# Second feed-forward layer in three single passes for 4 of 12 blocks of groups 1 to 7, router scores by products, new order

### What does this kernel compute?

```python
x = x + rec(layernorm(x))          # s = tanh(s A^T + u_t); s = g_t s + (1 - g_t) inp_t; 64 steps
x = x + mlstm(layernorm(x), ctx)   # per head: C = (q k^T) * exp(logD - max); h = C v / normaliser
xf = layernorm(x).reshape(-1, 128)
top1 = argmax(softmax(xf @ gate_w.T))                 # 2 experts
masked = xf[None] * one_hot(top1).T[:, :, None]
h = relu(einsum('end,edh->enh', masked, w1) + b1)     # hidden 512
routed = (einsum('enh,ehd->end', h, w2) + b2).sum(0)
shared = relu(xf @ sw1 + sb1) @ sw2 + sb2
x = x + routed + shared
```

### What was edited?

Blocks 2, 5, 8 and 11 of groups 1 to 7 take their second layer in three fp32r passes (28 blocks): ScalarE copies hid to a high part, GpSimd subtracts to form the rest, and the weights are split once. The other 68 blocks are as before. The router's score difference is now a product of TensorE (three passes, with a 128 x 128 matrix whose columns all hold the router's difference, so that every partition gets the score), and VectorE masks the already transposed high part and rest with it, in two instructions; the per-token reductions, the transposes of the masked activations, their copy and rest are gone. Half of the head copies (q_heads1) move from VectorE to ScalarE. The buffer inp lies where hid_hi and others lie later. All slots are new; there are 27 fillers in place of 31.

The diff, cut to its core (the slots of most operations, the new semaphores and the once-only split of the router's matrix are left out):

```diff
+SPLIT_VEC = ()
+SPLIT_GPS = (2, 5, 8, 11)
+SPLIT = tuple(sorted(SPLIT_VEC + SPLIT_GPS))
+NSP = len(SPLIT)
...
-    "fill": (393, 194, 280, 336, 491, 244, 131, 139, 425, 290, 220, 285, 217, 368, 145, 31, 436, 319, 398, 271,
-        276, 273, 304, 283, 17, 96, 20, 365, 26, 29, 188),
...
+    "fill": (879, 280, 27, 258, 235, 19, 350, 420, 379, 293, 16, 251, 213, 407, 208, 277, 33, 219, 1091, 309, 411,
+        403, 380, 1183, 416, 171, 20),
...
+    "hid_hi": (597, 613, 632, 661, 697, 723, 743, 760, 795, 820, 840, 859, 892, 927, 944, 962, 994, 1018, 1040,
+        1054, 1073, 1098, 1118, 1129, 1145, 1156, 1167, 1179),
+    "lo_gps": (601, 617, 634, 665, 700, 727, 747, 765, 798, 824, 841, 862, 896, 931, 947, 965, 1003, 1023, 1043,
+        1056, 1076, 1102, 1120, 1131, 1147, 1158, 1169, 1182),
+    "w2_hi": (106, 173, 368, 547),
+    "w2_lo": (335, 561, 576, 580),
...
-        inp = sb("inp", [P, S, NB])
...
+            inp = early.enter_context(nc.sbuf_tensor("inp", [P, S, NB], F32))
...
+                for j in at("w2_lo", n):
+                    r, k, w = split_runs()[j]
+                    pool.wait_ge(w2_hi_ready, j + 1)
+                    pool.tensor_tensor(w2_lo[:, r:r + w, :], w2_sb[:, k:k + w, :], w2_hi[:, r:r + w, :].bitcast(F32),
+                                       ALU.subtract).then_inc(w2_lo_ready, 1)
...
+                for j in at("lo_gps", n):
+                    g, k = 1 + j // len(SPLIT_GPS), SPLIT_GPS[j % len(SPLIT_GPS)]
+                    i = split_index(g, k)
+                    pool.wait_ge(hid_hi_ready, i + 1)
+                    pool.tensor_tensor(hid_lo[:, i % 3, :], hid[:, (NK * g + k) % 3, :], hid_hi[:, i % 3, :].bitcast(F32),
+                                       ALU.subtract).then_inc(lo_gps_ready, 1)
...
+                for i in at("hid_hi", n):
+
+                    g, k = 1 + i // NSP, SPLIT[i % NSP]
+                    act.wait_ge(hid_ready, NK * g + k + 1)
+                    if i == 0:
+                        act.wait_ge(w_ready, (NC - 1) * CT + 1)
+                    if i >= 3:
+                        before = NK * (1 + (i - 3) // NSP) + SPLIT[(i - 3) % NSP]
+                        act.wait_ge(l2_done, before + 1)
+                    act.activation(hid_hi[:, i % 3, :], hid[:, (NK * g + k) % 3, :], ACT.Copy).then_inc(hid_hi_ready, 1)
...
-                for g in at("e1_out", n):
-                    act.wait_ge(e1_t_done, g + 1)
-                    if g >= 1:
-                        act.wait_ge(l1_done, NK * g)
-                    act.activation(x3_hi[:, 2, :], ps_mix[:], ACT.Copy).then_inc(e1_t_ready, 1)
...
+                for g in at("q_heads1", n):
+
+                    act.wait_ge(q_t_ready, g + 1)
+                    if g == 0:
+                        act.wait_ge(pool_zero, 7)
+                    else:
+                        act.wait_ge(qk_done, g)
+                    for h in range(NH // 2, NH):
+                        r = slice(DH * h, DH * h + DH)
+                        last = act.activation(q_heads[r, :, h, :], q_t[r], ACT.Copy)
+                    last.then_inc(q_heads_ready[1], 1)
...
-                pe.wait_ge(hid_ready, n + 1)
+                first, last = k == 0, k == NK - 1
                 if k == 0 and g >= 1:
                     pe.wait_ge(y_t_ready, g)
                 if g == 0 and k % NHC == 0 and k <= NHC:
                     pe.wait_ge(w2_loaded[k // NHC], 16)
-                pe.matmul(ps_l2[:], w2_sb[:, k, :], hid[:, n % 3, :], start=(k == 0), stop=(k == NK - 1)).then_inc(l2_done, 1)
+                if g >= 1 and k in SPLIT:
+                    i = split_index(g, k)
+                    if i == 0:
+                        pe.wait_ge(w2_lo_ready, len(split_runs()))
+                    pe.wait_ge(hid_hi_ready, i + 1)
+                    pe.matmul(ps_l2[:], w2_hi[:, i % NSP, :], hid_hi[:, i % 3, :], start=first, stop=False)
+                    pe.matmul(ps_l2[:], w2_lo[:, i % NSP, :], hid_hi[:, i % 3, :], start=False, stop=False)
+                    if k in SPLIT_VEC:
+                        pe.wait_ge(lo_vec_ready, split_count(SPLIT_VEC, g, k))
+                    else:
+                        pe.wait_ge(lo_gps_ready, split_count(SPLIT_GPS, g, k))
+                    pe.matmul(ps_l2[:], w2_hi[:, i % NSP, :], hid_lo[:, i % 3, :], start=False, stop=last).then_inc(l2_done, 1)
+                else:
+                    pe.wait_ge(hid_ready, n + 1)
+                    pe.matmul(ps_l2[:], w2_sb[:, k, :], hid[:, n % 3, :], start=first, stop=last).then_inc(l2_done, 1)
...
-                for g in at("e1_turn", n):
-                    mix_free("e1_turn", g)
-                    pe.wait_ge(x3_e1_ready, g + 1)
-                    transposes(ps_mix, x3_e1).then_inc(e1_t_done, 1)
+                for _ in at("rd_turn", n):
+                    mix_free("rd_turn", 0)
+                    pe.wait_ge(rows_b_ready, 1)
+                    pe.transpose(ps_mix[:, 0:P], route_diff[:], ident[:]).then_inc(rd_turned, 1)
+                for g in at("route", n):
+                    mix_free("route", g)
+                    pe.wait_ge(x3_lo_ready, g + 1)
+                    pe.matmul(ps_mix[:], route_hi[:], x3_hi[:, 0, :], start=True, stop=False)
+                    pe.matmul(ps_mix[:], route_hi[:], x3_lo[:, 0, :], start=False, stop=False)
+                    pe.matmul(ps_mix[:], route_lo[:], x3_hi[:, 0, :], start=False, stop=True).then_inc(route_done, 1)
...
-                for g in at("e1_rest", n):
-                    dve.wait_ge(e1_t_ready, g + 1)
-                    dve.tensor_tensor(x3_lo[:, 2, :], ps_mix[:], x3_hi[:, 2, :].bitcast(F32), ALU.subtract).then_inc(e1_lo_ready, 1)
...
+                for k in range(2):
+                    for g in at(f"e1_{k}", n):
+
+                        dve.wait_ge(route_done, g + 1)
+                        if g >= 1:
+                            dve.wait_ge(l1_done, NK * g)
+                        part = (x3_hi, x3_lo)[k]
+                        last = dve.scalar_tensor_tensor(part[:, 2, :], ps_mix[:], 0.0, part[:, 0, :].bitcast(F32), ALU.is_gt, ALU.mult)
+                        if k == 1:
+                            last.then_inc(e1_ready, 1)
...
-                for g in at("route", n):
-
-                    dve.wait_ge(x3_ready, g + 1)
-                    if g == 0:
-                        dve.wait_ge(rows_b_ready, 1)
-                    else:
-                        dve.wait_ge(e1_t_done, g)
-                    for m in range(NTL):
-                        last = dve.tensor_tensor_reduce(x3_e1[:, m, :], x3[:, m, :], route_diff[:], 1.0, 0.0, ALU.mult, ALU.add,
-                                                        route[:, m:m + 1])
-                        then(last)
-                    settle()
-                    then(dve.tensor_scalar(pick[:], route[:], 0.0, None, ALU.is_gt))
-                    settle()
-                    dve.tensor_tensor(x3_e1[:], x3[:], pick[:].unsqueeze(2).to_broadcast([P, NTL, D]), ALU.mult).then_inc(x3_e1_ready, 1)
```

More of the change, by code:

```diff
@@ L29 @@
 NP1 = NC // 2
+SPLIT_VEC = ()
+SPLIT_GPS = (2, 5, 8, 11)
+SPLIT = tuple(sorted(SPLIT_VEC + SPLIT_GPS))
+NSP = len(SPLIT)
 PLAN = {
[L32 to L46, removed]
[3 rows of a table removed]
-    "base_a": (None, 68, 118, 169, 235, 323, 405, 540),
@@ L67 @@
[L67 to L73, removed]
[3 rows of a table removed]
-    "h_n": (347, 465, 581, 695, 781, 865, 950, 1044),
-    "h_square": (351, 468, 585, 698, 785, 878, 958, 1046),
@@ L113 @@
[L113 to L134, removed]
-        643),
@@ L148 @@
-    "gates_out": (269, 359, 479, 593, 705, 793, 889, 985),
-    "states1": (223, 262, 402, 525, 648, 668, 760, 852),
-    "states0": (196, 254, 300, 429, 548, 661, 756, 848),
-    "h_u": (358, 480, 591, 703, 795, 883, 967, 1052),
+    "load_chunk": (None, None, 9, 35, 63, 93, 151, 228),
+    "prep_stats0": (None, 13, 30, 53, 100, 125, 181, 259),
+    "prep_stats1": (None, 15, 32, 55, 103, 149, 196, 268),
+    "prep_aggr": (None, 18, 36, 60, 109, 153, 242, 270),
+    "prep_rstd": (None, 22, 38, 64, 112, 157, 250, 272),
@@ new lines @@
+    "prep_norm0": (None, 24, 48, 72, 127, 176, 261, 284),
+    "prep_norm1": (None, 26, 49, 81, 137, 218, 263, 290),
+    "prep_turn": (None, 31, 57, 89, 146, 225, 279, 347),
+    "prep_xt": (None, 34, 65, 97, 150, 227, 283, 354),
+    "prep_inp0": (None, 41, 69, 111, 160, 238, 308, 370),
+    "prep_inp1": (None, 43, 71, 115, 162, 241, 318, 372),
+    "prep_inp_out": (None, 47, 76, 123, 175, 244, 338, 390),
+    "prep_gate0": (None, 51, 83, 133, 187, 255, 343, 400),
+    "prep_gate1": (None, 54, 86, 139, 189, 271, 346, 405),
@@ new lines @@
+    "prep_gate_out": (None, 59, 108, 144, 215, 281, 349, 419),
[3 rows of a table added]
+    "base_a": (None, 74, 128, 178, 229, 323, 378, 494),
+    "residual_base": (10, 167, 336, 535, 543, 732, 864, 868),
+    "out_product": (226, 295, 434, 540, 667, 769, 863, 963),
[7 rows of a table added]
```

(169 more changed lines are left out.)

30 lines of the change are left out of this document (1 added, 29 removed), and 76 rows, old and new, of the table PLAN.

### What did one profiled run look like?

One profiled execution on the slowest core, in us unless ns is written; L12 is line 12 of the kernel. 1 busy time (PEld: TensorE's weight loads), 2 busy tenths in 40 slices (PEclk: granted clock), 3 DMA queues, 4 the chain that ended last, 5 costly groups with the idle time before them and its releaser, 6 DMA issues.

```text
span 322.5 us, 6479 instructions
## 1 busy us (share of the span) xinstructions
PE 302.7 (94%) x2247; PEld 218.3 (68%) x2247; DVE 213.5 (66%) x677; ACT 161.8 (50%) x346; POOL 110.5 (34%) x137
## 2 busy tenths in 40 slices
PE   1989999999899999999999999999999999999993
PEld 1768886887788766776766576667666665666651
DVE  2255454586878879688788978888769794454001
ACT  2445554464475474466466344544644454454540
POOL 3832536508033604331653345154341312310300
PEclk9999999999799999999999999999999999999998
DMA  4733210612012004102021200040020003100002
GB/s 120 240 106 101 77 55 2 163 36 68 2 49 53 0 4 99 32 3 61 7 74 28 67 0 3 13 120 14 21 68 0 0 4 98 36 0 2 0 0 65
DMA packets 24001, 15.24 MB, mean 47 GB/s; under 512 B 2569, under 2 KB 21538, under 8 KB 23970
## 3 DMA queue, kind: packets, MB, share of 16 engines
q1 hardware_dynamic: 23394, 14.58, 17.0%
q10 hardware_dynamic: 576, 0.26, 0.3%
HBM read 12.67 MB, written 2.16 MB: 46 GB/s over the span
## 4 chain that ended last, share of the span: by engine, by line
PE 80%; DVE 8%; issue 3%; ACT 3%; POOL 1%; SPq 1%; DMA 1%; DVEq 0%; POOLq 0%; ACTq 0%
PE ps_l L959 24%; PE ps_l L948 7%; PE ps_l L950 6%; PE ps_l L949 6%; PE ps_att L1066 5%; PE ps_pre L863 4%; PE ps_mix L784 4%; PE ps_mix L975 4%; DVE q_nat L1115 3%; PE ps_att L1078 2%; PE ps_mix L1042 2%; PE ps_l L815 2%; PE ps_mix L1014 2%; PE ps_pre L854 2%; PE ps_l L828 2%
## 5 line engine op out<-in xcount | busy, mean ns | idle before, releaser
L959 PE MATMUL ps_l<-hid,w_sb 128*128 128x512 f32 x192 | 93.0, 595 | 0.0
L715 ACT ACTIVATE hid<-ps_l,bias_cols 128x512 f32<-128x512 f32 x96 | 65.3, 687 | 55.1 <-PE ps_l L950 46.9
L948 PE MATMUL ps_l<-x_hi,w_hi 128*128 128x512 f32 x96 | 53.9, 561 | 0.0
L959 PEld LDWEIGHTS ps_l<-hid,w_sb 128*128 128x128 f32 x192 | 34.5, 189 | 20.5 <-issue 14.1
L950 PE MATMUL ps_l<-x_hi,w_lo 128*128 128x512 f32 x96 | 37.8, 394 | 0.0
L949 PE MATMUL ps_l<-x_lo,w_hi 128*128 128x512 f32 x96 | 37.6, 392 | 0.0
L630 ACT ACTIVATE ps_pre<-ps_pre 128x64 f32<-128x64 f32 x62 | 13.0, 209 | 37.8 <-PE ps_pre L863 37.8
L1141 DVE SCALAR_TENSOR_TENSOR neg_tg<-neg_tg,ps_pre 128x64 f32<-128x64 f32 x62 | 13.4, 216 | 26.6 <-ACT ps_pre L630 26.3
L863 PEld LDWEIGHTS ps_pre<-neg_tg,a_neg 128*128 128x128 f32 x122 | 21.2, 193 | 10.8 <-DVE neg_tg L1141 6.2
L505 POOL TENSOR_TENSOR s_t<-c,neg_tg 128x384 f32<-128x384 f32 (+1 forms) x16 | 17.8, 1120 | 31.3 <-PE ps_mix L1014 22.5
L585 POOL TENSOR_TENSOR decay<-causal,a_cols 128x1024 f32<-128x1024 f32 x8 | 15.4, 1924 | 36.1 <-ACT a_cols L758 36.1
(11 more groups left out here) (186 smaller groups left out, 580.0 us busy)
## 6 DMA issues: line engine op xcount, KB each, us to landing
arg<-row_scratch SPq DMA_DIRECT2D x16, 256.0 KB, 4.0
ctx_nat<-in_ctx SPq DMA_DIRECT2D x8, 256.0 KB, 3.7
x_g<-in_x SPq DMA_DIRECT2D x32, 64.0 KB, 2.2
out_x<-x SPq DMA_DIRECT2D x32, 64.0 KB, 1.8
x_tb<-in_x SPq DMA_DIRECT2D x14, 128.0 KB, 2.9
w_sb<-in_L_ffn_w SPq DMA_DIRECT2D x1, 512.0 KB, 6.2
w_nat<-in_L_ffn_w SPq DMA_DIRECT2D x1, 512.0 KB, 7.4
row_scratch<-nm_rows SPq DMA_DIRECT2D x32, 2.0 KB
```

Of the source, the lines that this page charges most:

```text
L715: act.activation(hid[:, m % 3, :], ps_l1[k % 2][:], ACT.Relu, bias=bias_cols[:, k:k + 1]).then_inc(hid_ready, 1)
L948: pe.matmul(ps_l1[k % 2][:], w1_hi[:, e, col:col + P], x3_hi[:, e, :], start=True, stop=False)
L959: pe.matmul(ps_l2[:], w2_sb[:, k, :], hid[:, n % 3, :], start=(k == 0), stop=(k == NK - 1)).then_inc(l2_done, 1)
```

### How fast was the old version?

| what | before |
|---|---|
| median time of 3 runs | 323.65 us (323.44 to 326.69) |
| profiled execution, time and span | 324.29 us, span 322.5 us |
| TensorE busy | 302.7 us (94%), 2247 products |
| VectorE busy | 213.5 us (66%) |
| ScalarE busy | 161.8 us (50%) |
| GpSimd busy | 110.5 us (34%) |
| chain that ended last | TensorE 80%, VectorE 8%, issue 3%, ScalarE 3%, GpSimd 1% |
| TensorE busy from 0 to 10 us, and from 310 to 322.5 us | 3.3 us, 7.3 us |
| TensorE busy from 10 to 310 us | 292.1 us |
| relu of one block on ScalarE (96 in all) | 687 ns |
| granted clock of TensorE, mean | 0.991 |

### What was expected?

TensorE was taken to bound the kernel nearly everywhere, busy 302.7 of 322.5 us. Split -4.4, router +2.4, fillers -1.7 and the end +0.8 summed to -2.9 us, giving 320.8 us, range 316.5 to 325.5.

### What happened to the run time?

New time over old: 1.0108, so slower.

The changed kernel took 327.3 us (median of 9 runs, 326.5 to 328.59) against 323.65 us before (323.04 to 326.69): ratio 1.0108, 95% interval 1.0086 to 1.0131. The profiled execution took 327.6 us, span 325.7 us.

A forecast was written before the change was run, and what follows sets the result against it.

The forecast's parts named there:

- 4.4 us had been forecast: Second layer: splitting a block into three passes saves TensorE 0.16 us, 4.4 us over 28 blocks.
- 2.4 us had been forecast: Router: three passes of 0.70 us replace four transposes, +0.3 us a group, 2.4 us over eight groups.
- at the end ... I add 0.8 us: Last block, a split one: copy of 0.7 us and rest of 1.3 us behind its relu, partly covered; +0.8 us.
- the other side of the range: TensorE stands for late split operands, some 0.35 us at each of 28 blocks: 330.5 us; chance 0.19 slower by over 1%.
- four fewer filler products ... give back 1.7 us: TensorE: four fewer fillers, at 0.43 us by their half-size columns, take 1.7 us off the time.
- VectorE's relief: VectorE loses about 20 us net, easing waits for normalised queries; little gain, as TensorE idles only some 8 us.

### Why was the prediction wrong?

**The outcome and its cause.** The forecast was 320.8 us and a range up to 325.5; the kernel took 327.3 us, 1.1% slower than before. The main cause is the router's move from VectorE to products on TensorE. The part that was to pay for it, the second layer of 28 blocks split in three passes, gave back almost nothing. The router's products, put alone into the old kernel with its order kept, made the kernel 1.0097 times as slow (1.0065 to 1.013), 3.1 of the 3.5 us that the ratios give; the interval is 2.1 to 4.2 us. With half of the head copies on ScalarE as well it was 1.0121, with the new order and fillers 1.0133, and with the split on top, the whole change, 1.0108. Of these steps only the first is clear of the intervals; the head copies (+0.8 us), the order (+0.4 us) and the split (-0.8 us) are each smaller than what the runs resolve. The steps are priced in this sequence; another sequence could share them out otherwise.

**Right: the pace of the work.** A split block takes 0.69 us in the chain against 0.86 us, and an account that charges every product with its usual time gives 4.9 us of TensorE work saved on 28 blocks; 4.4 us had been forecast. The score products cost 2.1 us more work than the transposes; 2.4 us had been forecast, and the measured cost of the router, 2.1 to 4.2 us, holds that too.

**Wrong: "at the end ... I add 0.8 us".** The prediction charged the longer path to a split operand only once, at the last block. It had seen that a split operand comes about 3 us after its first-layer block, and kept that for the other side of the range. In fact the side work cost about as much as the split saves: with copies and rests made but the products left in float32 the kernel took 333.75 us, without copies and rests 328.1 us. That is 5.65 us, or 0.2 us a split block, in place of 0.8 us once. With the copies alone it took 330.3 us, so most of it lies with the rests on GpSimd. Where it lands is seen when the traces of these kernels are set beside each other. The copies push relus back, most where ScalarE is busy without a gap for 9 us, three loads of activation tables of 1.28 us among its work: TensorE stood 0.76 us for one relu with the copies alone, and under 0.1 us before the same product without them. The rests cost in two ways. TensorE waited 1.5 us for rests directly, in four waits, 0.3 us of it at the last block, the only place that the prediction had charged. And work behind a rest in GpSimd's order came late: a residual sum followed a rest of 1.23 us near 220 us, and TensorE's waits for the normalised queries rose from 0.5 to 1.2 us. A reciprocal root of the layer norm also started 2.65 us late behind a rest, but TensorE's wait for the rows normalised with it is 2.8 us with the rests and without them, and with four roots moved ahead of the rests it stayed at 2.7 us while the kernel became 2.6 us slower. So the late roots are not the cause. About 1 us of the 5.65 arises before the first instruction of the split and stays open.

**Wrong: "four fewer filler products ... give back 1.7 us".** A filler product has no use but to fill a wait of TensorE, so to count its time as a gain supposes that no wait is left in its place. With the same parts in them, the new order with 27 fillers took 1.0133 of before and the old order with 31 took 1.0121: order and fillers together gave nothing back. What each of the two did alone no run shows.

**Wrong in its use: VectorE's relief.** The prediction said that little could come of some 20 us off VectorE, and that was so. Only 10.3 us came off in the whole change (14.9 us without the split), and with the router alone moved the waits for the normalised queries grew from 2.6 to 3.4 us although VectorE was busy 14.6 us less. But then the router's products are a plain loss in the old order: work added to the engine that sets the time in exchange for time on one that does not.

**The sum again.** Forecast: -4.4 and +0.8 for the split, +2.4 for the router, -1.7 for the fillers, -2.9 us. Measured by the steps: split -0.8, router +3.1, fillers and order together +0.4, head copies +0.8, which is +3.5 us. The largest misses are the split's side work (2.8 us) and the fillers and order (2.1 us).

**Also wrong on the way.** When the traces of before and after had been compared, the theory was that the split's side work had made the kernel slower. Without the split it was 328.1 us, no faster, and the theory fell: the side work explains why a saving of 4.9 us did not show, not why the time rose.

**What stays open.** Whether the router in the old order costs more than the 2.1 us of work that it adds is not settled: 2.1 us is the lower end of the interval of the measured 3.1 us, and the one trace shows 1.3 us more of standing, spread out. Putting the router back on VectorE in the new order took 334.88 us, against 328.1 us with the products. An order made around one placement of the work can punish the other: there the products are the better choice, although in the old order they were the loss. The relation of the head copies to the order is not separated further.

### What carries over to other kernels?

Where one engine is busy over 90% of the time, cost a change by that engine's pace, but price each copy or rest that the saving needs by what stands behind it in the order of its own engine, not by whether that engine is full: here 17.6 us on ScalarE at 58% and 37.0 us on GpSimd at 45% used up 4.9 us of TensorE work. Work moved onto the engine that sets the time is a loss unless a wait goes away for it. Time of filler products is not counted as a gain when they are taken out: here four fewer, with a new order, gave nothing back. And a late instruction in the chain is not yet the price of a change: the same wait can stand in the kernel without the change, as it did for the late roots here. One part of a change that is scheduled by a table of slots is priced in its own order, since 4 changed slots cost 2.6 us here.

### What did the runs show of the hardware?

A VectorE instruction can be held for the length of a GpSimd instruction that started just before it. Four normalise instructions of VectorE over SBUF take 1.11 us alone (timeline of the kernel before):

```profile
123.78 1.11 DVE L1115 TENSOR_SCALAR x<-x,mv_g,rstd_g 128x128 f32<-128x128 f32 x4
```

In the kernel after, the same four took 2.99 us, while GpSimd made two sums:

```profile
126.94 2.99 DVE L1206 TENSOR_SCALAR x<-x,mv_g,rstd_g 128x128 f32<-128x128 f32 x4
```

```profile
126.84 2.49 POOL L528 TENSOR_TENSOR x_g<-x_g,b_out_rows 128x512 f32<-128x512 f32 x2 [0.41 <-DMA x_g<-in_x]
```

The single records of the trace are plainer: two of the four took 1.25 and 1.31 us, each beside one GpSimd sum of 1.27 us that had started 0.10 and 0.04 us earlier, and the other two 0.33 us. Near 160 us the last of four took 1.94 us beside GpSimd's mask of 1.94 us. The Trainium skill, page "SBUF — State Buffer", section "Who interferes with whom", states that a VectorE instruction in a two-port mode contends with GpSimd for a shared port pair, that whoever issues first holds it for the whole instruction while the other blocks, and that `tensor_scalar` can enter such a mode. The trace agrees in the times, 1.25 and 1.31 us beside 1.27 us; in which mode these instructions ran, it does not show. So each rest on GpSimd is also a possible 1.3 us for VectorE. VectorE was busy 199.0 us with the copies alone and 202.0 us with the rests besides, at the same instructions, and 14.4 us longer than before with the split in the old order.

Taking each VectorE instruction that lies beside one of GpSimd against the 20th percentile of its form, and only excesses over 0.15 us, VectorE was held about 16 us in the kernel before, 23 us after, and 17 us after without the split. With the split in the old order it was about 31 us.

TensorE's clock fell to 1.2 GHz after it had stood 2.53 us for VectorE at 225 us, in the kernel with the router back on VectorE, and stayed there for 6.8 us. Its other three executions had a mean granted clock of 0.992, those of the kernel without this edit 0.996 to 0.997, so the lower clock is a part, not measured by itself, of why that kernel was the slowest of the new order.
